# Gated cross-attention with an expert-memory FFN: a score from two weight loads, with K's high and low part in one matmul

## The chip, the cores and the metric

The kernel runs on one NeuronCore of a Trainium2 chip. The metric is the time of one execution on the device in microseconds (us), as the median of several runs. A profiled execution gives the trace that the rows below are from.

## The reference

For two batches of 512 queries and 1024 keys, width 1024, 32 heads of 128, everything in fp32:

```
q = layernorm(x) @ Wq ; k = ctx @ Wk ; v = ctx @ Wv        (per head)
score = q k^T / sqrt(128) + mask_bias                      (mask hides keys)
x = x + tanh(g_xattn) * (softmax(score + position_bias) @ v) @ Wo
x = x + tanh(g_ffn) * ffn(layernorm(x))
```

The mask says which keys of a batch are seen; with these inputs it is a window of keys, at most 160 wide in each batch. The FFN picks the best 8 of 256 memory slots for each token, mixes their values through a narrow bottleneck, and scales them by a gate that an uncertainty unit computes.

## The kernel before, in words

At its start the kernel looks at the mask and chooses one of three programs; with these inputs it is the one called tight, in which a head sees KW = 160 keys of each batch, 320 columns in all. The matmuls are fp32r, and each number is split into a high part (rounded, written by ScalarE's copy) and a low part (the rest, written by VectorE's subtraction, the helpers `less`, lines 1029 and 1030). A product is then three matmuls: high x high, high x low, low x high (`PASSES`, line 52).

The attention stage goes through 32 heads, unrolled, as five programs that run side by side (SyncE, GpSimd, VectorE, TensorE, ScalarE), one for each engine, in a hand-written order, tied by counting semaphores. One head g on TensorE (`head`, line 2262):

1. For each of T = 8 tiles of 128 queries (4 of each batch): `scores` (line 2224), three matmuls with Q^T's tile as the weights and 160 columns of K^T moving, into `score_half[t % 2]`, one of two PSUM banks; then three of the 24 matmuls of V's projection (`v_mms`, weights V, 320 columns, bank `turn_ps[0]`). Tile t >= 2 waits until VectorE has read tile t - 2 (`score_sb`).
2. K of the next head, 24 matmuls of 320 columns (`proj_ps[0]`).
3. V is turned (4 transposes into `score_half[0]`), then the probabilities in three groups of 4 transposes (`turn_p`, line 2240), into `turn_ps[0]`, `turn_ps[1]`, `score_half[1]`. The first group waits for batch 0's share, the second for batch 1's (`norm_done`).
4. Q of the next head, first half, 24 matmuls of 512 columns.
5. Probabilities x V (`pv`, line 2246), 8 matmuls of 512, into `head_ps` and `out_ps`.
6. Q of the next head, second half, 24 matmuls of 512.

VectorE's order in a head (`head`, line 1436): `score(g, t)` for t = 0 to 7, which adds the bias tile to the scores in PSUM, writes the sum to `probs_n` and its negated row maximum to `row` (one custom instruction and an accumulator read); behind score 0 the low part of Q's second half (`kq(g, 2)`, line 1030); behind score 1, in the first head only, the low part of the next K weight; behind score 5 `share_p(g, 0)` and behind score 7 `share_p(g, 1)`: four instructions (lines 1401 to 1408) that turn row sums into factors and multiply the probabilities by them. Then come the low parts of the next K, of V turned, of the turned probabilities, of the V weight, of Q's first half, of the head's output, and of the K and Q weights two heads on. In the last head, work for the FFN stands between these (`take_n`, the list `FILLS_N`).

ScalarE's order: the high part of Q's second half, an exponential for each tile with its row sum (`exp`, line 2934, waits for `score_sb`), a copy of V out of PSUM (`vT_all`, line 2941), and the high parts of all that is named above. GpSimd adds the mask to each bias tile of the next head (`L943`), two SBUF inputs. SyncE issues every load: bias tile t of the next head once score t is done (line 745), the weights when their low parts are made, and the store of a head's output.

After the attention stage the output projection runs in three sweeps over the heads, with the FFN's parts between them; the change doesn't touch this.

Before the change, `head_ps` and `turn_ps[1]` aren't used in step 1 at all.

Of the kernel before, what the change touches and what calls it, by code (L numbers as in the profile page):

```python
# [32 lines left out]
ALU = mybir.AluOpType  # L33
# [9 lines left out]
P = 128  # L43
# [5 lines left out]
NO_SCORE = 1.5e38  # L49
LEAST_SUM = 1e-30  # L50
HI, LO = 0, 1
# [4 lines left out]
def program(nc, x, ctx_in, bias, mask, g_xattn, g_ffn, Wq, Wk, Wv, Wo, ffn_Wq, ffn_Wr, ffn_keys, ffn_values,  # L56
# [6 lines left out]
    QT = S // P  # L63
# [6 lines left out]
    T = B * QT  # L70
# [9 lines left out]
    KW = 160  # L80
# [85 lines left out]
    qT_p = at("qT_p", (KQ_K[0] + 4 * KB, 8 * KB), [P, 2, B * S], F32R)  # L166
# [11 lines left out]
    kT_n = at("kT_n", part(KQ_K, 0, 3), [P, 2, TC], F32R)  # L178
    v_n = at("v_n", part(VV, 0, 4), [P, 2, VT_TILES, DH], F32R)
    bias_n = at("bias_n", (VV[0] + 4 * KB, 5 * KB), [P, T, KW])  # L180
# [16 lines left out]
    negmax_p, rowsum_p, safe_sum_p, recip_p, coef_p = (row[:, i, :] for i in range(5))  # L197
# [63 lines left out]
    with ExitStack() as stack:  # L261
# [5 lines left out]
        turn_ps = [bank("turn_ps0"), bank("turn_ps1")]  # L267
        head_ps = bank("head_ps")
        out_ps = bank("out_ps")
        score_half = [score_ps[:, 0:BANK], score_ps[:, BANK:]]  # L270
# [32 lines left out]
        ACC_ALL = ACC + [proj_ps[0], proj_ps[1], head_ps, out_ps]  # L303
        P_BANKS = [turn_ps[0], turn_ps[1], score_half[1]]
        V_TURNED = score_half[0]
        MID_ROWS = (slice(0, P // 2), slice(P // 2, P))
        N_TURN, N_QUERY, N_MISC = proj_ps, head_ps, out_ps
        N_UNITS = proj_ps
# [9 lines left out]
        def probs_tile(t):  # L318
            return probs_n[:, t % QT, t // QT * KW:(t // QT + 1) * KW]
# [24 lines left out]
        def sem(name):  # L344
            return stack.enter_context(nc.semaphore(name))
# [18 lines left out]
        went_on = {"sp": sem("went_on_sp"), "dve": sem("went_on_dve")}  # L364
# [19 lines left out]
        score_done = sem("score_done")  # L384
        score_sb = sem("score_sb")
# [7 lines left out]
        oT_lo = sem("oT_lo")  # L393
# [5 lines left out]
        scaled = sem("scaled")  # L399
        pool_out = sem("pool_out")  # L400
        norm_done = sem("norm_done")
        oT_out = sem("oT_out")
        oT_load = [sem(f"oT_load{i}") for i in range(4)]
        wo_load = [sem(f"wo_load{i}") for i in range(4)]
# [101 lines left out]
        for unit, tiles in enumerate(SWEEP_TILES):  # L506
            for tile in tiles:
                H_AT[tile] = len(order_n)
                t = tile % QT
                order_n += [(tile, [(hs_n[:, t, (c + k) * P:(c + k + 1) * P], P) for k in range(4)],  # L510
                             lambda p, t=t, c=c: hT[:, p, c:c + 4, t * P:(t + 1) * P], P, True) for c in (0, 4)]
# [489 lines left out]
        def _(dve):  # L1001
            V = nc.vector
# [362 lines left out]
            def attend_tight():  # L1365
                count[0], norms[0] = INIT_STEPS, 0

                def kq(g, part_):
                    dve.wait_ge(kq_hi, 3 * g + part_ + 1)
                    if part_ == 0:  # L1370
                        ins = less(kT_n[:, LO, :], proj_ps[0][:, 0:TC], kT_n[:, HI, :])
                    else:
                        cols = slice((part_ - 1) * S, part_ * S)
                        ins = less(qT_p[:, LO, cols], proj_ps[part_ % 2][:, :], qT_p[:, HI, cols], SCALE)
                    ins.then_inc(kq_lo, 1)
# [11 lines left out]
                def score(g, t):  # L1387
                    if t == 0:
                        dve.wait_ge(p_turned, TT * g)
                    dve.wait_ge(score_done, T * g + t + 1)  # L1390
                    dve.wait_ge(bias_masked, T * g + t + 1)

                    dve.sem_inc(went_on["dve"], 1)
                    V.tensor_tensor_reduce(probs_tile(t), score_half[t % 2][:, 0:KW], bias_n[:, t, :], -1.0, NO_SCORE,  # L1394
                                           ALU.add, ALU.min, negmax_p[:, t:t + 1]).then_inc(score_sb, 1)

                def share_p(g, b):

# [11 lines left out]
                def v_all(g):  # L1410
                    dve.wait_ge(v_hi, g + 1)
                    turned_v = V_TURNED.rearrange("p (t d) -> p t d", d=DH)
                    for b in range(B):
# [20 lines left out]
                        less(into[:, LO, :], raw_n[m], into[:, HI, :]).then_inc(weight_lo[m], 1)  # L1434

                def head(g, first, last):
                    for t in range(T):
                        score(g, t)
                        if t == 0:
                            kq(g, 2)  # L1440
                        if first and t == 1:
                            weight_n("k", 1)
                        if t == 5:
                            share_p(g, 0)
                    share_p(g, 1)
                    if first:
                        weight_n("q", 1)

                    def fill(n):
                        if last:  # L1450
                            for k in FILLS_N[n]:
                                take_n(k)

                    fill(0)
                    if not last:
                        kq(g + 1, 0)
                    v_all(g)
                    for n in range(TT):
                        pT_tile(g, n)
                    weight_n("v", g + 1)  # L1460
                    if last:
                        split_wo(0)
                    fill(1)
                    if not last:
                        kq(g + 1, 1)
                    out_n(g, 0)
                    out_n(g, 1)
                    weight_n("k", g + 2)
                    weight_n("q", g + 2)
                    if last:  # L1470
                        split_wo(1)
                    fill(2)
                    if last:
                        split_wo(2)
# [357 lines left out]
        def _(pe):  # L1832
# [10 lines left out]
            def split_product(dst, stationary, moving, chunks=(0,)):  # L1843
                return product(dst, [(stationary(a, c), moving(b, c)) for c in chunks for a, b in PASSES])
# [335 lines left out]
            def attend_tight():  # L2180
                def kq(g, n, bank_free):

                    part_, n = n // (3 * NC), n % (3 * NC)
                    if n == 0:
                        pe.wait_ge(weight_lo["q" if part_ else "k"], g + 1)
                        if bank_free[part_]:
                            pe.wait_ge(*bank_free[part_])
                    if part_ == 0:
                        mm = project(proj_ps[0], "k", ctxT_n, slice(0, TC), n)
                    else:  # L2190
                        mm = project_n(proj_ps[part_ % 2], wq_n[g % 2], xnT_p, slice((part_ - 1) * S, part_ * S), n)
                    if n == 3 * NC - 1:
                        mm.then_inc(kq_ps, 1)
# [30 lines left out]
                def scores(g, t, first):  # L2224
                    if t % QT == 0:
                        pe.wait_ge(kq_lo, 3 * g + 2 + t // QT)
                    if t == 0 and first:
                        pe.wait_ge(start_lo, 22)
                    if t >= 2:
                        pe.wait_ge(score_sb, T * g + t - 1)  # L2230
                    b = t // QT
                    split_product(score_half[t % 2][:, 0:KW], lambda a, c: qT_p[:, a, t * P:(t + 1) * P],
                                  lambda h, c: kT_n[:, h, b * KW:(b + 1) * KW]).then_inc(score_done, 1)

                def turn_v(g):
                    pe.wait_ge(vT_sb, g + 1)
                    pe.wait_ge(score_sb, T * g + T - 1)
                    turn_blocks(V_TURNED, [vT[:, k * P:(k + 1) * P] for k in range(VT_TILES)]).then_inc(v_turned, 1)

# [1108 lines left out]
```

## Time and profile before

| | us |
|---|---|
| runs, median of 3 | 1297.95 (1295.99 to 1298.06) |
| profiled execution, its own time | 1298.19 |
| span of the profiled execution | 1296.4 |
| TensorE matmuls busy | 1234.6 (95%) |
| VectorE / ScalarE / GpSimd busy | 768.6 (59%) / 587.3 (45%) / 192.1 (15%) |
| mean granted clock of TensorE | 0.979 of full |

The span is the time between the first and the last instruction in the trace; the execution's own time has some 1.8 us more around it. Engines: PE is TensorE's matmuls, PEld its weight loads, DVE VectorE, ACT ScalarE, POOL GpSimd, SP SyncE. Busy times overlap between engines, and matmuls overlap each other, so a matmul's duration in a row is longer than the distance to the next one. A chain's pieces, in contrast, lie end to end.

### The profile page before, as it was taken

Reading aid. Unit: us, or ns where it says so; the run is one execution under the profiler, and the core shown is the slowest. Engines: PE = TensorE matmul, PEld = TensorE weight load, DVE = VectorE, ACT = ScalarE, POOL = GpSimd, SP = SyncE. Lnnn points to the kernel's source line nnn. Section 1 sums busy time; section 2 is a strip of 40 time slices with the busy share of each in tenths; the row PEclk is TensorE's granted clock in tenths of the full one; section 3 lists DMA queues with packets and bytes.
Section 4 is the critical chain, followed back from the end, with each engine's and each line's share of the span. In section 5 each row is a group of like instructions: output and inputs, shape, how many; then the busy total and the mean of one; then the engine's idle time right before and its main releaser. Section 6 shows DMA issues by size and latency. Waiting matters only on the chain.

```text
span 1296.4 us, 19557 instructions
## 1 busy us (share of the span) xinstructions
PE 1234.6 (95%) x6719; PEld 1080.1 (83%) x6719; DVE 768.6 (59%) x1617; ACT 587.3 (45%) x1220; POOL 192.1 (15%) x283
## 2 busy tenths in 40 slices
PE   2799999999999999999999999899999999999986
PEld 2689889899899899899899899778888787788864
DVE  6666666766666666666666666532222573564466
ACT  2355555555555555555555555431111243353533
POOL 0112112112112112112112112000000041002022
PEclk9799999999999999999999999899999999999988
DMA  8244354354354454454464454765555566566623
GB/s 264 62 120 137 105 170 133 108 171 128 113 171 124 118 169 122 118 171 118 119 174 115 121 173 122 222 234 193 190 193 193 193 254 224 195 242 219 229 73 132
DMA packets 195760, 208.45 MB, mean 161 GB/s; under 512 B 14595, under 2 KB 146693, under 8 KB 195525
## 3 DMA queue, kind: packets, MB, share of 16 engines
q1 hardware_dynamic: 195652, 207.12, 51.0%
q8 instruction: 55, 0.90, 0.3%
q14 instruction: 53, 0.43, 0.1%
HBM read 169.33 MB, written 37.75 MB: 160 GB/s over the span
## 4 chain that ended last, share of the span: by engine, by line
PE 92%; DVE 4%; ACT 1%; DMA 1%; issue 1%; DVEq 0%; SPq 0%; ACTq 0%
PE proj_ps L2198 27%; PE turn_ps L2339 10%; PE score_ps L2339 9%; PE turn_ps L1849 9%; PE proj_ps L1849 9%; PE score_ps L1840 6%; PE proj_ps L2339 3%; PE turn_ps L1835 3%; PE score_ps L1835 3%; PE proj_ps L2381 2%; PE head_ps L2258 2%; PE out_ps L2258 2%; PE out_ps L2339 2%; PE head_ps L2339 2%; PE proj_ps L2317 1%; PE head_ps L2371 1%
## 5 line engine op out<-in xcount | busy, mean ns | idle before, releaser
L1029 DVE TENSOR_TENSOR wo_n<-wo_in,wo_n 128x1024 fp32r<-128x1024 f32 x96 | 127.0, 1324 | 219.2 <-ACT wo_n L2662 219.0
L943 POOL TENSOR_TENSOR bias_n<-bias_n,hide_n 128x160 f32<-128x160 f32 x256 | 141.4, 576 | 664.2 <-DMA bias_n<-in_fside_Bx32xSxS_dram 611.8
L2662 ACT ACTIVATE wo_n<-wo_in 128x1024 fp32r<-128x1024 f32 x96 | 101.7, 1059 | 255.5 <-PE out_ps L2339 139.6
L2198 PE MATMUL proj_ps<-xnT_p,wq 128*128 128x512 f32 x768 | 182.7, 394 | 1.4 <-DVE xnT_p L1029 1.4
L2198 PE MATMUL proj_ps<-xnT_p,wq_odd 128*128 128x512 f32 x768 | 181.3, 391 | 0.0
L2198 PEld LDWEIGHTS proj_ps<-xnT_p,wq 128*128 128x128 f32 x768 | 144.0, 189 | 31.5 <-DVE xnT_p L1029 1.8
L2198 PEld LDWEIGHTS proj_ps<-xnT_p,wq_odd 128*128 128x128 f32 x768 | 143.0, 188 | 29.3
L1849 PE MATMUL turn_ps<-ctxT_n,wv 128*128 128x320 f32 x768 | 164.7, 323 | 0.0
L1394 DVE CUSTOM_DVE_ANT_0 probs_n<-score_ps,bias_n 128x160 f32<-128x160 f32 x256 | 79.9, 321 | 125.5 <-PE score_ps L1840 66.2
L2938 ACT ACTIVATE probs_n<-probs_n,row 128x160 f32<-128x160 f32 x256 | 109.4, 428 | 95.1 <-DVE row L1394 94.9
L2339 PE MATMUL turn_ps<-wo_n,oT_in 128*128 128x512 f32 x576 | 148.9, 394 | 0.0
L2339 PE MATMUL score_ps<-wo_n,oT_in 128*128 128x512 f32 x576 | 146.3, 390 | 0.0
L2339 PEld LDWEIGHTS score_ps<-wo_n,oT_in 128*128 128x128 f32 x576 | 108.1, 188 | 22.9
L2662 ACT ACTIVATE qT_p<-proj_ps 128x512 fp32r<-128x512 f32 x64 | 38.2, 597 | 196.1 <-PE proj_ps L2198 196.1
L2339 PEld LDWEIGHTS turn_ps<-wo_n,oT_in 128*128 128x128 f32 x576 | 106.3, 188 | 22.6 <-issue 1.3
L1849 PE MATMUL proj_ps<-ctxT_n,wk 128*128 128x320 f32 x768 | 119.3, 312 | 1.4 <-DVE ctxT_n L1029 1.4
L1840 PE MATMUL score_ps<-kT_n,qT_p 128*128 128x160 f32 x768 | 118.7, 264 | 2.0 <-DVE row L1394 2.0
L1840 PEld LDWEIGHTS score_ps<-kT_n,qT_p 128*128 128x128 f32 x768 | 116.4, 190 | 4.8 <-issue 2.3
L1849 PEld LDWEIGHTS proj_ps<-ctxT_n,wk 128*128 128x128 f32 x768 | 115.3, 190 | 1.7 <-DVE ctxT_n L1029 1.7
L1849 PEld LDWEIGHTS turn_ps<-ctxT_n,wv 128*128 128x128 f32 x768 | 115.8, 192 | 0.0
L964 POOL TENSOR_SCALAR hs_n<-hs_n,scal 128x1024 f32<-128x1024 f32 x8 | 23.2, 2903 | 415.5 <-PE proj_ps L2317 415.5
L1030 DVE SCALAR_TENSOR_TENSOR qT_p<-proj_ps,qT_p 128x512 fp32r<-128x512 f32 x64 | 44.1, 689 | 50.6 <-ACT qT_p L2662 50.2
(237 smaller groups left out, 1630.1 us busy)
## 6 DMA issues: line engine op xcount, KB each, us to landing
wo_in<-in_L_xattn_Wo_dram SPq DMA_DIRECT2D x96, 512.0 KB, 4.3
oT_dram<-oT_n SPq DMA_DIRECT2D x64, 512.0 KB, 3.9
bias_n<-in_fside_Bx32xSxS_dram SPq DMA_DIRECT2D x256, 80.0 KB, 2.2
raw<-in_L_xattn_Wk_dram SPq DMA_DIRECT2D x32, 512.0 KB, 5.0
raw<-in_L_xattn_Wq_dram SPq DMA_DIRECT2D x32, 512.0 KB, 5.5
raw_v<-in_L_xattn_Wv_dram SPq DMA_DIRECT2D x32, 512.0 KB, 4.1
oT_in<-oT_dram SPq DMA_DIRECT2D x32, 512.0 KB, 4.0
oT_in<-oT_dram SPq DMA_DIRECT2D x64, 256.0 KB, 2.7
```

What stands on the lines that cost most here:

```text
L943: nc.gpsimd.tensor_tensor(bias_n[:, n, :], bias_n[:, n, :], hide_n[:, n, :], ALU.add).then_inc(bias_masked, 1)
L1029: return V.tensor_tensor(dst, src, hi.bitcast(F32), ALU.subtract)
L1030: return V.scalar_tensor_tensor(out=dst, in0=src, scalar=scale, in1=hi.bitcast(F32), op0=ALU.mult, op1=ALU.subtract)
L1394: V.tensor_tensor_reduce(probs_tile(t), score_half[t % 2][:, 0:KW], bias_n[:, t, :], -1.0, NO_SCORE, ALU.add, ALU.min, negmax_p[:, t:t + 1 ...
L1835: last = pe.transpose(dst[:, n * P:n * P + rows], blk, ident[0:rows, 0:rows])
L1840: mm = pe.matmul(dst, a, b, start=(n == 0), stop=(n == len(pairs) - 1))
L1849: return pe.matmul(dst[:, 0:cols.stop - cols.start], w[m][:, a, c * DH:(c + 1) * DH], src[:, b, c, cols], start=(n == 0), stop=(n == 3 * N ...
L2198: return pe.matmul(dst[:, 0:cols.stop - cols.start], weights[:, a, c * DH:(c + 1) * DH], src[:, b, c, cols], start=(n == 0), stop=(n == 3 ...
L2258: mm = pe.matmul(PV_BANKS[n // 2][:, :], v_n[:, a, 3 * (n // 2), :], pT_n[:, n, h, :], start=(n == 0 and (a, h) == PASSES[0]), stop=(n == ...
L2339: mm = pe.matmul(ACC_ALL[j][:, :], oT_in[:, k % 4, t // 2, a, t % 2 * P:(t % 2 + 1) * P], wo[k % 3][:, b, n * BANK:(n + 1) * BANK], start= ...
L2662: return A.activation(dst, src, ACT.Copy, scale=scale)
L2938: A.activation(probs_tile(t), probs_tile(t), ACT.Exp, bias=negmax_p[:, t:t + 1], scale=-1.0, accum_out=rowsum_p[:, t:t + 1]).then_inc(exp_ ...
```

## The change

Each tile's scores are made by two matmuls. The first has Q's high tile as weights and 320 moving columns, K high (160) and K low (160), and writes two halves of a bank; the second has Q's low tile as weights and moves K high (160) into the first half. VectorE has a new instruction for each tile, `add_low`, which adds the second half to the bias tile in place; `score` then waits for that (`low_added`) and adds the first half. `add_low` of tile t + 1 is issued ahead of `score` of tile t. Q's second half (`kq(g, 2)`) goes from behind score 0 to behind `add_low` 0. The scores rotate over four banks: the two of before, `turn_ps[1]` and `head_ps`. A tile waits on TensorE for the score four tiles back instead of two, and tile 3 for the low output part of the head before, which is read from `head_ps`.

```diff
+        SCORE_BANKS = [score_half[0], score_half[1], turn_ps[1][:], head_ps[:]]
...
+        low_added = sem("low_added")
...
                 def score(g, t):
                     if t == 0:
                         dve.wait_ge(p_turned, TT * g)
+                    dve.wait_ge(low_added, T * g + t + 1)
+
+                    dve.sem_inc(went_on["dve"], 1)
+                    V.tensor_tensor_reduce(probs_tile(t), SCORE_BANKS[t % 4][:, 0:KW], bias_n[:, t, :], -1.0, NO_SCORE,
+                                           ALU.add, ALU.min, negmax_p[:, t:t + 1]).then_inc(score_sb, 1)
+
+                def add_low(g, t):
                     dve.wait_ge(score_done, T * g + t + 1)
                     dve.wait_ge(bias_masked, T * g + t + 1)
-
-                    dve.sem_inc(went_on["dve"], 1)
-                    V.tensor_tensor_reduce(probs_tile(t), score_half[t % 2][:, 0:KW], bias_n[:, t, :], -1.0, NO_SCORE,
-                                           ALU.add, ALU.min, negmax_p[:, t:t + 1]).then_inc(score_sb, 1)
+                    V.tensor_tensor(bias_n[:, t, :], SCORE_BANKS[t % 4][:, KW:2 * KW], bias_n[:, t, :], ALU.add).then_inc(low_added, 1)
...
                 def head(g, first, last):
+                    add_low(g, 0)
                     for t in range(T):
+                        if t + 1 < T:
+                            if t == 0:
+                                kq(g, 2)
+                            add_low(g, t + 1)
                         score(g, t)
-                        if t == 0:
-                            kq(g, 2)
...
-                    if t >= 2:
-                        pe.wait_ge(score_sb, T * g + t - 1)
-                    b = t // QT
-                    split_product(score_half[t % 2][:, 0:KW], lambda a, c: qT_p[:, a, t * P:(t + 1) * P],
-                                  lambda h, c: kT_n[:, h, b * KW:(b + 1) * KW]).then_inc(score_done, 1)
+                    if t >= 4:
+                        pe.wait_ge(score_sb, T * g + t - 3)
+                    if t == 3 and g:
+                        pe.wait_ge(oT_lo, 2 * g - 1)
+                    own, bank = slice(t // QT * KW, (t // QT + 1) * KW), SCORE_BANKS[t % 4]
+                    pe.matmul(bank[:, 0:2 * KW], qT_p[:, HI, t * P:(t + 1) * P], kT_n[:, :, own], start=True, stop=False)
+                    pe.matmul(bank[:, 0:KW], qT_p[:, LO, t * P:(t + 1) * P], kT_n[:, HI, own], start=False, stop=True).then_inc(score_done, 1)
```

## Rows read from the trace of the kernel before

**Rows 1.** The page: busy us, share of the span, instructions.
```profile
PE 1234.6 (95%) x6719; PEld 1080.1 (83%) x6719; DVE 768.6 (59%) x1617; ACT 587.3 (45%) x1220; POOL 192.1 (15%) x283
```

**Rows 2.** The chain of waits, one head: start, length in us, what.
```profile
434.42 0.30 PE score_ps L1840 x3
434.71 0.48 PE turn_ps L1849 x3
...
440.61 3.52 PE proj_ps L1849 x24
444.12 0.44 PE score_ps L1835 x4
...
445.87 5.48 PE proj_ps L2198 x24
...
458.61 0.30 PE score_ps L1840 x3
```

**Rows 3.** Busy time by stretches, heads 1 to 30: length, engines, clock, DMA.
```profile
95.55:821.35 725.80, 725.80 (x4322) 658.85 (x4320) 483.53 (x1168) 388.67 (x928) 132.03 (x240) 1.00 0.49 140
```

**Rows 4.** Who waited for whom, PE, 62 to 835: us, times, longest.
```profile
PE score_ps L1840 <- DVE row L1394: 2.0, 1, 2.0
```

**Rows 5.** The timeline, PE: start, length, instructions (tiles 0 and 5).
```profile
434.25 0.46 PE L1840 MATMUL score_ps<-kT_n,qT_p 128*128 128x160 f32 x3
...
438.13 0.46 PE L1840 MATMUL score_ps<-kT_n,qT_p 128*128 128x160 f32 x3
```

**Rows 6.** Groups of instructions by form, VectorE: count, busy us, mean ns.
```profile
L1029 DVE TENSOR_TENSOR oT_n<-head_ps,oT_n 128x512 fp32r<-128x512 f32 x32 | 22.1, 692 | 18.7 <-ACT oT_n L2662 18.7
...
L1029 DVE TENSOR_TENSOR kT_n<-proj_ps,kT_n 128x320 fp32r<-128x320 f32 x32 | 15.7, 492 | 30.4 <-ACT kT_n L2662 30.4
```

**Rows 7.** The timeline, VectorE, same head: scores 5 to 7, both shares.
```profile
438.81 0.33 DVE L1394 CUSTOM_DVE_ANT_0 probs_n<-score_ps,bias_n 128x160 f32<-128x160 f32 x1 [0.45 <-PE score_ps L1840]
...
439.06 0.17 DVE L1401 TENSOR_SCALAR row<-row 128x4 f32<-128x4 f32 x1
...
440.42 0.32 DVE L1394 CUSTOM_DVE_ANT_0 probs_n<-score_ps,bias_n 128x160 f32<-128x160 f32 x1
...
440.66 0.32 DVE L1394 CUSTOM_DVE_ANT_0 probs_n<-score_ps,bias_n 128x160 f32<-128x160 f32 x1
...
441.74 0.49 DVE L1401 TENSOR_SCALAR row<-row 128x4 f32<-128x4 f32 x1 [0.76 <-ACT probs_n L2938]
...
442.85 0.98 DVE L1408 TENSOR_TENSOR probs_n<-probs_n,row 128x512 f32<-128x512 f32 x1
```

**Rows 8.** The timeline, weight loads, same head: second turn of probabilities.
```profile
444.73 0.47 PEld L1835 LDWEIGHTS turn_ps<-ident,probs_mid 128*128 128x128 f32 x4
```

**Rows 9.** The timeline, two other heads: first score, second share's last instruction.
```profile
603.61 0.46 PE L1840 MATMUL score_ps<-kT_n,qT_p 128*128 128x160 f32 x3
...
612.08 0.68 DVE L1408 TENSOR_TENSOR probs_n<-probs_n,row 128x512 f32<-128x512 f32 x1
...
748.77 0.46 PE L1840 MATMUL score_ps<-kT_n,qT_p 128*128 128x160 f32 x3
...
757.81 0.98 DVE L1408 TENSOR_TENSOR probs_n<-probs_n,row 128x512 f32<-128x512 f32 x1
```

**Rows 10.** The timeline, GpSimd: heads at 434.25 and at 603.61.
```profile
440.00 4.63 POOL L943 TENSOR_TENSOR bias_n<-bias_n,hide_n 128x160 f32<-128x160 f32 x8 [19.41 <-DMA bias_n<-in_fside_Bx32xSxS_dram]
...
609.93 1.95 POOL L943 TENSOR_TENSOR bias_n<-bias_n,hide_n 128x160 f32<-128x160 f32 x4 [0.94 <-DMA bias_n<-in_fside_Bx32xSxS_dram]
```

**Rows 11.** The chain of waits, first head: issue before tile 4; V turned.
```profile
72.69 0.14 issue
...
81.25 0.44 PE score_ps L1835 x4
```

**Rows 12.** The timeline, ScalarE, head at 434.25: V copied from PSUM.
```profile
441.62 0.63 ACT L2662 ACTIVATE vT<-turn_ps 128x256 f32<-128x256 f32 x2
```

**Rows 13.** The chain of waits, last head.
```profile
836.58 3.80 issue
```

## The prediction

> **What bounds the kernel now.** I read the page first: TensorE is busy for 95% of the span [rows 1]. The chain of waits, cut to one head of the attention stage, says what that busy time is: it stays on TensorE from one head's first score to the next, with no wait in it, and a head takes 24.19 us (434.42 to 458.61) [rows 2]. All 30 periods between the second head's start (95.55) and the last head's (821.35) are like this: 725.80 us, TensorE busy for all of it [rows 3]. TensorE's own wait list for the attention stage has one entry for a score, 2.0 us, in the first head [rows 4]. So whatever TensorE saves in a head is saved in the span, until another engine's answer comes too late. Which answer is nearest to that I read from the timelines of VectorE, ScalarE and TensorE in one head; I count time there from the head's first score matmul, S (434.25 in the head shown [rows 5]).
>
> **What TensorE saves.** Per tile there are three score matmuls of 160 columns (0.30 us) and three V matmuls of 320 (0.48 us), 0.775 us from tile to tile [rows 2]. What one matmul costs: K's 24 of 320 columns take 3.52 us, 0.146 each; Q's 24 of 512 take 5.48, 0.228 each; four transposes of 128 columns take 0.44, 0.110 each [rows 2]. From 512 to 320 the cost falls by 0.42 ns a column; by that line 128 columns would cost 0.066, and they cost 0.110. So short matmuls pay a floor, which I take to be the next weight load. A score matmul costs (0.775 - 3 x 0.146)/3 = 0.112: at the floor. The change makes of three weights two: 0.146 + 0.112 = 0.258 instead of 0.336, **0.078 us saved a tile, 0.62 a head**. The columns stay 480. The 320 moving columns come from two pieces of K; no row has that, so the bounds are: nothing saved if they cost two short matmuls (0.224), and 0.091 if they cost only columns (0.133). I take 0.078, from K's row.
>
> The columns of a matmul are the same ones before and after, and a rule that counts columns alone speaks against the change: the Trainium skill, "TensorE: Matmul & The Clock Gate", section "Back-to-back issue gap", gives N/2.4 + 2.5 ns for a gap, by which a tile would save 2.5 ns and the kernel 0.6 us. The rows above have 0.112 where columns alone make 0.067, so the rule is not taken for the sum; the same page's section on LDWEIGHTS (128 columns by 1.2 GHz, an estimate of 107 ns) is near the floor in the trace.
>
> **What VectorE gets.** One more instruction a tile, 256 in all: an add of 128x160 with one input from PSUM. The same kind takes 492 ns for 320 columns and 692 for 512 [rows 6], 1.04 ns a column, so 0.33 us for 160; the next instruction starts 0.08 before an end (two scores of 0.32 start 0.24 apart [rows 7]), so it occupies 0.245. Bounds: 0.17 (columns alone) and 0.33. An add and a score are 0.49 in a tile of 0.697: VectorE keeps the pace while tiles come in. What is moved: score t now stands behind the add of tile t+1, so it waits for the next tile's matmuls; the Q low part (0.69 long, as the 512 columns of rows 6) stands behind an add instead of a score. Behind them in VectorE's queue are the first share (weights of the softmax, batch 0), the last two scores and the second share; ScalarE's exponentials wait for the scores, SyncE's loads of the next bias too, and GpSimd's masking behind those (they come 0.7 to 1.1 late and are needed a head later, hidden). TensorE's own new waits hide: tile 4 asks for score 0 (done near S+2.0: add 0, Q low, add 1 and the score in a row from S+0.6; asked for at S+2.8), and tile 3 asks for the high-and-low output of the head before, copied 4 us earlier. ScalarE gets no instruction.
>
> **The tail is not hidden.** Now: the matmuls of a tile start 0.68 before VectorE's score of it (438.13 to 438.81 [rows 5, 7]); the first share starts at S+4.81, score 6 at S+6.17, the second share at S+7.49, ending S+9.58 [rows 7]. TensorE needs it for its second turn of probabilities, whose first weight load is at S+10.48 [rows 8], the matmul 0.11 behind it (0.110 a turn [rows 2]): 0.9 us to spare. After: tile 6 starts at 6 x 0.697 = S+4.18; the last matmul of a pair starts 0.15 behind the first, that of a triple 0.20 (0.30 for three [rows 2]), so 0.05 sooner, so its add starts at S+4.81; add 6 and score 5 are 0.49, and the first share starts at S+5.30, 0.49 later than now. Then comes add 7, 0.245, ahead of score 6. Everything behind is **0.73 later** against S: score 7, the exponentials and the second share. TensorE arrives 0.62 earlier. The spare of 0.9 becomes a wait.
>
> How long: in the 30 heads the second share ends between S+9.15 (head at 603.61) and S+10.02 (748.77) [rows 9], with a mean of 9.49 over the ends read in the same view. The spread comes from GpSimd: a share's big multiply takes 0.98 while it masks the next bias (440.00 to 444.63) and 0.68 once it has stopped (611.88, the multiply at 612.08) [rows 7, 9, 10]. Mean after: 9.49 + 0.73 = S+10.22. A TensorE matmul follows VectorE's end by 0.14 (the 0.14 of issue in the first head [rows 11]), or by 0.25 if its weight load of 0.11 is not ahead of the wait: S+10.36 to 10.47, against S+10.59 - 0.62 = 9.97 unhindered. So **a wait of 0.39 to 0.50, I take 0.45**, and of the 0.62 some 0.17 is left. V's turn is a nearer thing than it was, but not the later one: ScalarE's copy ends at S+8.00 here [rows 12], 0.73 later S+8.7, or 9.1 in a mean head, against an unhindered S+9.09; a wait there is inside the other. After the turns come 5.4 us of Q's matmuls, which cover what VectorE does late.
>
> By the Trainium skill, "SBUF — State Buffer", "Who interferes with whom", VectorE and GpSimd share a port pair as an exclusive lock; taken for the adds too, up to one masking (0.49) would come on top of the tail. The scores, with one input in PSUM like the adds, take 0.32 inside GpSimd's burst and 0.33 ahead of it [rows 7], so the sum has none of it.
>
> **First and last head.** In the first, TensorE stands for 2.0 us at tile 4 for score 2 [rows 4], as two banks hold two tiles and VectorE is held by a weight. With four banks it stands at tile 6 for the same score, at the same moment, with two tiles to go instead of four (at 0.78 a tile and more, as the stage's clock is lower there). VectorE then needs, from 72.36 (0.33 ahead of the 72.69 of [rows 11]): eight adds and scores 2.0, the first share 1.6, add 7 0.25, and 3.0 from score 6 to the second share's end (mean, S+6.53 to 9.49): 79.2. TensorE's second turn of probabilities could then start at 79.4; it starts at 82.1 (V's turn at 81.25 and two turns of 0.44 [rows 11]). I take 2.3 us, bounds 0.6 (as every head) and 2.7. In the last head the tail is 0.7 later but TensorE stands 3.80 us behind it for a load [rows 13]: nothing either way.
>
> **The sum.** 30 x 0.17 = 5.1, and 2.3: **7.4 us less**. The profiled execution has 1298.19 us around its span of 1296.4; the median of the runs is 1297.95, 0.24 less, and I take the difference from that: **1290.5 us**.
>
> **The rivals.** (a) *Most of it given back*, the forecast: waits of 0.3 to 0.6 a head, 1285 to 1294.5. (b) *The tail stays hidden*: GpSimd's bias, loaded later, leaves the shares alone, or the add is short; up to 30 x 0.62 + 2.5 = 21 us, 1277. Against it: even the earliest head (9.15 + 0.73 + 0.14 = 10.02) is past 9.97. (c) *VectorE's tail becomes the bound*, slower: place, the second turn of probabilities; the first share now runs from S+5.3, wholly in GpSimd's burst, and the second too, so that every head is like the latest, S+10.02 + 0.73: a wait of 0.98, 0.36 more than is saved, 30 x 0.36 - 2.3 = 8.5, 1306.5. It decides from a wait of 0.70 a head (0.62 + 2.3/30). For it: today's first share is often done before the burst is under way, as in the head at 434.25. Against it: GpSimd's last pair waits for loads that the late scores release, and so moves back with the share. (d) *The weight load is not what a score pays*: no saving on TensorE, the tail then 1.2 late (tile 6 at its present time, two adds, one score), ending S+10.69 against 10.48: 0.35 x 30 - 2.3 = 8, 1306. Against it is the transposes' 0.110.
>
> **How the numbers follow.** Chances: (a) 0.58, (b) 0.16, (c) 0.22, (d) 0.04. A measurement here can tell about 0.2% (2.6 us) from no change. (a) is faster by more than that but for 0.06; (b) is faster; of (c) 0.09 lies within 0.2% and 0.13 beyond; (d) is slower. Faster 0.68, within 0.15, slower 0.17. The range is 1281 to 1301; outside lie (b) below 1281, about 0.06, and (c) and (d) above 1301, about 0.12. (a) alone is 1285 to 1294.5.
>
> **What would show it.** Right: two score matmuls a tile on TensorE, 512 in all; tiles 0.70 apart; V and K as now; an idle entry of TensorE, on VectorE's probabilities, of 0.3 to 0.6 us in each head at the second turn; first share near S+5.3, second ending near S+10.2; period near 24.0. Wrong: no such entry (b); one above 0.7 (c); tiles still 0.775 apart (d); or adds over 0.4 us.

## The result, and the profile after

The changed kernel takes 1280.75 us (median of 5 runs, 1278.82 to 1283.29), the kernel before 1297.95: the ratio is 0.9871, with a 95% interval of 0.9857 to 0.9884. That is 17.2 us less where 7.4 was forecast, 0.25 us below the range's lower end of 1281. The profiled execution's span is 1278.9 us, 17.5 less than before.

The page (busy us, share of the span, instructions), against [rows 1]: TensorE has 256 matmuls and 19 busy us less, VectorE 256 instructions and 57 busy us more.

```profile
PE 1215.6 (95%) x6463; PEld 1058.0 (83%) x6463; DVE 825.2 (65%) x1873; ACT 586.4 (46%) x1220; POOL 187.6 (15%) x283
```

Busy time by stretches: the start, the first head and heads 1 to 30. Columns: length, PE, PEld, DVE, ACT, POOL, granted clock, DMA share, GB/s.

```profile
0.00:67.43 67.43, 35.23 (x163) 29.84 (x163) 43.65 (x92) 19.42 (x32) 4.97 (x16) 0.87 0.51 156
67.43:93.47 26.04, 24.37 (x138) 21.38 (x136) 20.50 (x49) 15.85 (x34) 5.64 (x8) 1.00 0.45 130
93.47:803.99 710.52, 710.11 (x4082) 640.53 (x4080) 537.50 (x1408) 388.03 (x928) 127.21 (x240) 1.00 0.49 143
```

The 30 middle heads took 725.80 us [rows 3] and take 710.52: 15.28 of the 17.5 are here, 0.51 a head. The first head went from 28.01 (67.54 to 95.55) to 26.04, 1.97 less; 0.1 at the start and 0.1 behind the attention stage make up the rest.

The chain of waits in a head with nothing late (start, length, what), tiles 0 and 1:

```profile
93.63 0.14 PE score_ps L2243
93.85 0.48 PE turn_ps L1858 x3
94.33 0.15 PE score_ps L2243
94.55 0.48 PE turn_ps L1858 x3
95.03 0.15 PE turn_ps L2243
```

A tile takes 0.70 (93.63 to 94.33, 94.33 to 95.03), in place of 0.775 [rows 2]. Heads without a wait take 23.60 (117.05 to 140.65 by the first score), 0.593 less than before. But the mean of the 30 is 710.52/30 = 23.684: 0.084 a head is waited. In the head at 353.70 it is 0.51, and the chain leaves TensorE at tile 6:

```profile
358.06 0.15 PE turn_ps L2243
358.20 0.09 PE turn_ps L2244
...
358.56 0.32 DVE probs_n L1395
...
359.83 0.98 DVE probs_n L1414
360.81 0.23 DVE bias_n L1401
...
361.32 0.30 ACT probs_n L2949
...
361.75 0.52 ACT probs_n L2949 x2
362.29 0.53 DVE row L1407
...
363.51 0.61 DVE probs_n L1414
364.12 0.04 issue
364.16 0.66 PE turn_ps L1844 x4
```

This is the tail that the prediction describes, in its order: score 5, first share, add 7, the last scores and exponentials, second share, and TensorE's second turn of probabilities behind it. TensorE's wait list shows much less than this costs (us in total, times, longest):

```profile
PE turn_ps L2243 <- DVE row L1395: 1.0, 1, 1.0
PE turn_ps L1844 <- DVE probs_n L1414: 0.7, 3, 0.3
PE proj_ps L2207 <- DVE wq_odd L1031: 0.3, 1, 0.3
```

It gives 0.7 us in three waits at the second turn; the periods give 30 x 0.084 = 2.5. By the periods 11 of the 30 heads lose 0.07 to 0.51 us and the others 0.02 at most. A short wait is hidden in the modelled ends of matmuls (four transposes took 0.66 above instead of 0.44), so small waits have to be read from the distance between heads.

VectorE's timeline in the head at 425.03 (compare [rows 7], whose head starts at 434.25), and TensorE's matmuls of tile 6:

```profile
429.23 0.31 PE L2243 MATMUL turn_ps<-kT_n,qT_p 128*128 128x320 f32 x1
429.38 0.24 PE L2244 MATMUL turn_ps<-kT_n,qT_p 128*128 128x160 f32 x1
```

```profile
429.65 0.33 DVE L1401 TENSOR_TENSOR bias_n<-turn_ps,bias_n 128x160 f32<-128x160 f32 x1
...
430.13 0.17 DVE L1407 TENSOR_SCALAR row<-row 128x4 f32<-128x4 f32 x1
...
431.49 0.32 DVE L1401 TENSOR_TENSOR bias_n<-head_ps,bias_n 128x160 f32<-128x160 f32 x1
431.72 0.32 DVE L1395 CUSTOM_DVE_ANT_0 probs_n<-turn_ps,bias_n 128x160 f32<-128x160 f32 x1
...
433.93 0.98 DVE L1414 TENSOR_TENSOR probs_n<-probs_n,row 128x512 f32<-128x512 f32 x1
```

The add starts 0.42 behind tile 6's first matmul (429.23 to 429.65); it is 0.32 to 0.33 long, and the next score starts 0.23 behind one (431.49 to 431.72), as forecast. The first share starts at S+5.10, where 5.30 was forecast.

### The profile page after: what moved, and what is told of

Same layout as the page of the kernel before. It is cut to its first block, busy times and chain, and to the rows that moved or that the text cites. A ratio compares the mean times of both kernels' runs of the same rounds, so it can differ in the third digit from the quotient of the medians.

```text
span 1278.9 us, 19525 instructions
## 1 busy us (share of the span) xinstructions
PE 1215.6 (95%) x6463; PEld 1058.0 (83%) x6463; DVE 825.2 (65%) x1873; ACT 586.4 (46%) x1220; POOL 187.6 (15%) x283
## 4 chain that ended last, share of the span: by engine, by line
PE 90%; DVE 5%; ACT 2%; DMA 1%; issue 1%; DVEq 0%; SPq 0%; ACTq 0%
PE proj_ps L2207 27%; PE turn_ps L2350 10%; PE score_ps L2350 10%; PE turn_ps L1858 9%; PE proj_ps L1858 8%; PE proj_ps L2350 3%; PE turn_ps L1844 3%; PE score_ps L1844 3%; PE proj_ps L2392 2%; PE head_ps L2269 2%; PE out_ps L2269 2%; PE out_ps L2350 2%; PE head_ps L2350 2%; PE score_ps L2243 1%; PE proj_ps L2328 1%
## 5 line engine op out<-in xcount | busy, mean ns | idle before, releaser
L945 POOL TENSOR_TENSOR bias_n<-bias_n,hide_n 128x160 f32<-128x160 f32 x256 | 136.9, 559 | 653.0 <-DMA bias_n<-in_fside_Bx32xSxS_dram 601.0
L1401 DVE TENSOR_TENSOR bias_n<-score_ps,bias_n 128x160 f32<-128x160 f32 x128 | 41.2, 322 | 71.6 <-PE score_ps L2244 63.3
L1031 DVE TENSOR_TENSOR pT_n<-turn_ps,pT_n 64x512 fp32r<-64x512 f32 (+1 forms) x96 | 65.9, 686 | 1.5
L2673 ACT ACTIVATE pT_n<-turn_ps 64x512 fp32r<-64x512 f32 (+1 forms) x96 | 53.5, 591 | 1.2 <-PE turn_ps L1844 0.7
```

What stands on the lines that cost most here:

```text
L945: nc.gpsimd.tensor_tensor(bias_n[:, n, :], bias_n[:, n, :], hide_n[:, n, :], ALU.add).then_inc(bias_masked, 1)
L1031: return V.tensor_tensor(dst, src, hi.bitcast(F32), ALU.subtract)
L1401: V.tensor_tensor(bias_n[:, t, :], SCORE_BANKS[t % 4][:, KW:2 * KW], bias_n[:, t, :], ALU.add).then_inc(low_added, 1)
L2673: return A.activation(dst, src, ACT.Copy, scale=scale)
```

## The experiments

All times are medians; each ratio is to the kernel before, run on the same chip, with its 95% interval. S is the first score matmul of a head. "Mean" is over the 30 middle heads.

### The hand-over from TensorE to VectorE

The largest miss in the tail is the distance from a tile's first matmul to VectorE's answer: 0.42 for the add, where the prediction carried over 0.62 from the score's 0.68.

```diff
 def score(g, t):
     ...
-    dve.sem_inc(went_on["dve"], 1)
     ...
 def add_low(g, t):
     ...
     dve.wait_ge(bias_masked, T * g + t + 1)
+    dve.sem_inc(went_on["dve"], 1)
     V.tensor_tensor(bias_n[:, t, :], ...)
```

> The kernel after, with VectorE's bookkeeping signal (a semaphore increment of its sequencer) moved from score to add_low, where it stands between the wait for TensorE and the add; everything else is as in the kernel after (1280.75 us). It asks why VectorE starts 0.42 us behind a tile's first score matmul in the changed kernel and 0.68 in the kernel before, where I had forecast 0.62. Theory: that signal between a wait and an instruction costs about 0.2 us and the new add stands in front of it. Then adds start about 0.62 behind the tile's first matmul, the first share at S+5.3 and the second share ends 0.2 later (mean S+10.1), TensorE waits some 0.25 us a head instead of 0.09: about 1286 us. Rival: the custom instruction itself starts later than a plain add, or three matmuls end later than two. Then adds still start at 0.42, and the time is that of the kernel after, 1280 to 1282.

Measured: 1282.82 us, ratio 0.9892 (0.9877 to 0.9907). The add of tile 0 starts 0.56 behind the first matmul (402.60 to 403.16):

```profile
402.60 0.31 PE L2243 MATMUL score_ps<-kT_n,qT_p 128*128 128x320 f32 x1
```

```profile
403.16 0.32 DVE L1401 TENSOR_TENSOR bias_n<-score_ps,bias_n 128x160 f32<-128x160 f32 x1 [1.86 <-PE score_ps L2244]
```

So the signal costs 0.14, not 0.2. The second share ends 0.11 later in the mean (S+10.01), heads take 23.75, 0.07 more, and the time is between the two theories' values. The mechanism is there; it explains 0.14 of the 0.26. For the other side of it the signal was moved in the kernel before:

```diff
 def score(g, t):
+    dve.sem_inc(went_on["dve"], 1)
     dve.wait_ge(score_done, T * g + t + 1)
     dve.wait_ge(bias_masked, T * g + t + 1)
-    dve.sem_inc(went_on["dve"], 1)
     V.tensor_tensor_reduce(...)
```

> The kernel before, with VectorE's signal ahead of the score's waits instead of between them and the score. One look for the distance from a tile's first score matmul to VectorE's score (0.68 us now). Theory: the signal between a wait and an instruction costs what the run with the signal in front of the add showed (0.42 became 0.56): the distance is 0.54. Rival: what an instruction waits behind doesn't matter for the custom one: 0.68. The time is that of the kernel before either way (heads of 24.19 us).

Measured: heads of 24.19 us, one run of 1294.6. The score starts 0.50 behind the first matmul (406.56 to 407.06) at tile 0 and at tile 5, where it was 0.64 and 0.68:

```profile
407.06 0.32 DVE L1393 CUSTOM_DVE_ANT_0 probs_n<-score_ps,bias_n 128x160 f32<-128x160 f32 x1 [1.80 <-PE score_ps L1839]
```

The custom instruction does the same: 0.14 (tile 0) to 0.18 (tile 5) is the signal. The remaining 0.50 to 0.42 comes from the next run, in which a plain add waits for three matmuls: 0.50 as well. So the kind of instruction plays no part, and pair against triple is 0.08.

### One part alone

```diff
-pe.matmul(bank[:, 0:2 * KW], qT_p[:, HI, ...], kT_n[:, :, own], start=True, stop=False)
+pe.matmul(bank[:, 0:KW], qT_p[:, HI, ...], kT_n[:, HI, own], start=True, stop=False)
+pe.matmul(bank[:, KW:2 * KW], qT_p[:, HI, ...], kT_n[:, LO, own], start=False, stop=False)
```

> The kernel after, with only the 320-column matmul undone: Q high meets K high and K low in two matmuls of 160 columns into the two halves, and the third as before. VectorE's add, its order and the four banks stay. Theory: the saving of TensorE is the one weight load less (0.078 us a tile). Then tiles are 0.775 apart again, a head takes 24.19 us with no wait (the second share ends near S+10.5 in the middle of its spread against a need near S+10.5, so single waits of 0.1 or 0.2), and the kernel takes 15 to 19 us more than the kernel after: 1296 to 1299. Rival: part of the gain was the banks or the order of VectorE: then it takes 1290 or less.

Measured: 1297.35 us, ratio 1.0001 (0.9989 to 1.0013): with the add, its order and the four banks, but one matmul and its weight load more, nothing of the 17.2 us is left. Tiles of the head at 433.12 are 0.78 apart:

```profile
433.12 0.23 PE L2243 MATMUL score_ps<-kT_n,qT_p 128*128 128x160 f32 x1
433.19 0.28 PE L2244 MATMUL score_ps<-kT_n,qT_p 128*128 128x160 f32 x1
433.30 0.28 PE L2245 MATMUL score_ps<-kT_n,qT_p 128*128 128x160 f32 x1
433.90 0.24 PE L2243 MATMUL score_ps<-kT_n,qT_p 128*128 128x160 f32 x1
```

The columns are 480 a tile in both kernels, so what the pair saves is one weight load with its matmul. Each matmul brings its own load (6463 of both on the changed kernel's page), and no run separates the load from a fixed cost of the matmul itself; that it is the load is the prediction's reading. The Trainium skill, "TensorE: Matmul & The Clock Gate", "Back-to-back issue gap", gives N/2.4 + 2.5 ns for a matmul by itself, by which, as an estimate, the two would be 2.5 ns a tile apart; the runs have 0.075 us. The same section says that in a stream of weight loads and matmuls both set the spacing, and that the formula is too low for few columns. So the section didn't speak against the change, though the prediction took it so, and the trace agrees with it: 0.110 us at 128 columns [rows 2], where the formula makes an estimate of 0.056. The mean head takes 24.26, 0.06 above 24.19, as VectorE's later tail (second share S+10.35) reaches TensorE in some heads: these 1.9 us nearly use up the 2.4 that the first head still gains (25.63 in place of 28.01).

```diff
 # in the kernel before
-if t >= 2: pe.wait_ge(score_sb, T * g + t - 1)
+if t >= 4: pe.wait_ge(score_sb, T * g + t - 3)
+if t == 3 and g: pe.wait_ge(oT_lo, 2 * g - 1)
-split_product(score_half[t % 2][:, 0:KW], ...)
+split_product(SCORE_BANKS[t % 4][:, 0:KW], ...)
```

> The kernel before, with the scores rotating over four banks and nothing else of the change: three score matmuls a tile, no add. Theory: the 17.2 us are 15.3 from the pair of matmuls in 30 heads and 2 from the banks in the first head, where TensorE had stood 2.0 us for a bank. Then the heads still take 24.19 us, the first head some 1.5 to 2 us less, in all about 1296 us. Rival: the banks free TensorE elsewhere too (a bank's hand-over hidden in the matmuls' spacing): then tiles are closer than 0.775 and the time is 1290 or less.

Measured: 1293.74 us, ratio 0.9978 (0.9969 to 0.9987). Heads 1 to 30 still take 24.19; the first takes 24.95 instead of 28.01, 3.1 less, where 1.5 to 2 were expected. Its wait for a bank fell from 2.0 us [rows 4] to this entry:

```profile
PE turn_ps L1841 <- DVE row L1395: 0.4, 1, 0.4
```

The rest of the 3.1 goes with the clock. In the kernel before, TensorE stands for 2.0 us, and behind that, tiles start 1.28 and 1.44 us apart (73.67, 74.95, 76.39) in place of 0.775; the granted clock from 74.00 to 75.50 is 0.50, the level of 1.2 GHz, and 0.94 in the whole head. With four banks it is 1.00 in the whole first head.

In the changed kernel the first head has a clock of 1.00 too, though TensorE stands for 1.0 us at tile 6, and takes 26.04. That is 1.1 more than with the banks alone: 0.6 at tile 6, and twice about 0.5 behind the second share, once for the share itself and once for VectorE's low part of the Q weight, which in this head is next in its queue. The shorter tiles give 0.6 of it back.

```profile
79.04 1.51 DVE L1031 TENSOR_TENSOR wq_odd<-raw,wq_odd 128x1024 fp32r<-128x1024 f32 x1
```

```profile
79.17 0.66 PE L1844 MATMUL turn_ps<-ident,probs_mid 128*128 128x128 f32 x4 [0.33 <-DVE probs_n L1414]
...
80.60 5.78 PE L2207 MATMUL proj_ps<-xnT_p,wq_odd 128*128 128x512 f32 x24 [0.34 <-DVE wq_odd L1031]
```

### What holds the tail

```diff
 if t == 5:
-    share_p(g, 0)
 ...
+share_p(g, 0)
 share_p(g, 1)
```

> The kernel after, with the first share moved from behind score 5 to behind score 7. Theory: the tail that meets TensorE is the queue on VectorE, first share and then add 7 and two scores ahead of the last exponential. With the share moved, score 7 is issued near S+5.8 in place of S+7.3, the first share runs while ScalarE does the last exponentials, the second ends near S+9.0 to 9.4, TensorE waits in none of the 30 heads, and each takes 23.60 us: 2.5 us less than the kernel after, about 1278 us. Rival: TensorE's waits come from something else (V's copy, the first turn of probabilities waiting for the later first share): then the time is 1281 or more, with a wait at the first turn.

Measured: 1279.71 us, ratio 0.9864 (0.9849 to 0.9879). Score 7 is at S+5.85 as expected, but the second share still ends at S+9.88 in the mean, up to 10.46, and heads take 23.73. The theory's end of 9.0 to 9.4 fell. The timeline of the head at 403.02, VectorE and GpSimd, shows why:

```profile
409.90 0.98 DVE L1414 TENSOR_TENSOR probs_n<-probs_n,row 128x512 f32<-128x512 f32 x1
410.80 0.45 DVE L1407 TENSOR_SCALAR row<-row 128x4 f32<-128x4 f32 x1
...
411.88 0.98 DVE L1414 TENSOR_TENSOR probs_n<-probs_n,row 128x512 f32<-128x512 f32 x1
```

```profile
409.20 4.46 POOL L945 TENSOR_TENSOR bias_n<-bias_n,hide_n 128x160 f32<-128x160 f32 x7 [0.97 <-DMA bias_n<-in_fside_Bx32xSxS_dram]
```

Both shares now lie whole inside GpSimd's burst here, and both big multiplies are at their long value. What the queue gained, the burst took: 1279.71 is no difference clear of noise from 1280.75. It goes both ways, as the one instruction of GpSimd beside the second multiply takes 0.93, where those beside neither share take 0.49:

```profile
412.28 0.93 POOL L945 TENSOR_TENSOR bias_n<-bias_n,hide_n 128x160 f32<-128x160 f32 x1
```

Two runs remove the burst, one by leaving the mask out of 159 of the 160 columns, one by moving it:

```diff
-nc.gpsimd.tensor_tensor(bias_n[:, n, :], bias_n[:, n, :], hide_n[:, n, :], ALU.add)
+nc.gpsimd.tensor_tensor(bias_n[:, n, 0:1], bias_n[:, n, 0:1], hide_n[:, n, 0:1], ALU.add)
```

> The kernel after, with GpSimd adding the mask to one column of each bias tile instead of 160: keys outside the mask then count in the softmax, so this part of the computation is left out. Theory: the spread of the second share's end (S+9.57 to 10.41) is GpSimd's masking in the way of the shares' instructions with two SBUF inputs. Then every share takes about 1.36 us, the second ends near S+9.5 in every head, TensorE waits in none, and the kernel takes 2.5 us less than the kernel after, about 1278 us. Rival: the spread comes from loads or from ScalarE: then the ends still spread over 0.8 us and the time is 1280 to 1282.

Measured: 1276.34 us, ratio 0.9842 (0.9826 to 0.9857). Every head takes 23.60, the first share lasts 1.44 (S+5.11 to 6.55), the second ends at S+9.48 (9.46 to 9.74). All 64 big multiplies take 0.68 or 0.69, where the changed kernel has 24 of 0.97 or 0.98; one of them:

```profile
426.73 0.68 DVE L1414 TENSOR_TENSOR probs_n<-probs_n,row 128x512 f32<-128x512 f32 x1
```

```diff
 for n in range(T):
+    if n == 0 and g:
+        pool.wait_ge(norm_done, B * g)
     pool.wait_ge(bias_in[n], DMA * (g + 1))
     nc.gpsimd.tensor_tensor(bias_n[:, n, :], bias_n[:, n, :], hide_n[:, n, :], ALU.add)
```

> The kernel after, with GpSimd waiting for the second share of the head before it masks the next head's bias: the eight instructions move behind the shares, nothing is left out. Theory: both shares are then free of GpSimd, the second ends near S+9.5, TensorE waits in none of the 30 heads (23.60 each), and the masking (4 us from S+9.5) is done a dozen us before the next head needs it; VectorE's instructions there take their second input from PSUM, or have time. 2.5 us less than the kernel after, about 1278. Rival: the burst then slows VectorE's other instructions with two SBUF inputs (the V weight's low part) and a wait appears elsewhere: 1281 or more.

Measured: 1275.36 us, ratio 0.9841 (0.9822 to 0.9859), the same to 1 us as with the masking left out. Busy time of heads 1 to 30 (columns as above), and GpSimd's burst in the head at 420:

```profile
89.70:797.70 708.00, 708.00 (x4082) 641.05 (x4081) 526.40 (x1408) 387.73 (x928) 108.89 (x240) 1.00 0.49 144
```

```profile
429.63 3.63 POOL L947 TENSOR_TENSOR bias_n<-bias_n,hide_n 128x160 f32<-128x160 f32 x8 [19.97 <-DVE probs_n L1416]
```

The stretch is 708.00 = 30 x 23.60, so TensorE waits nowhere in it. The burst itself is 0.45 an instruction instead of 0.58 [rows 10], as nothing of VectorE's holds it up either. Both moved together:

> The kernel with the masking behind the shares (e8) and the first share behind score 7 (e2) together. Theory: e2 gained nothing because it put both shares into GpSimd's burst; without the burst the shares take 1.36 each, the second ends near S+8.9, earlier than in any run so far, and the heads stay at 23.60, as TensorE alone sets them: the time of e8, 1274 to 1278. Rival: the late end in e2 came from the order itself: then the second share ends later than S+9.4 here too.

(The edit is e8's and e2's.) Measured: 1274.61 us, ratio 0.9826 (0.9807 to 0.9845). The shares take 1.36 each (404.25 to 405.61 to the next), the second ends at S+8.90, heads stay at 23.60:

```profile
404.25 0.17 DVE L1409 TENSOR_SCALAR row<-row 128x4 f32<-128x4 f32 x1
...
405.61 0.16 DVE L1409 TENSOR_SCALAR row<-row 128x4 f32<-128x4 f32 x1
...
406.36 0.69 DVE L1416 TENSOR_TENSOR probs_n<-probs_n,row 128x512 f32<-128x512 f32 x1
```

So e2's late end was the burst and not its order. e8 and e11 are about 22 us faster than the kernel before; between the two their intervals overlap. Against the changed kernel (0.9857 to 0.9884) e11's interval lies lower and e8's touches it, so what shows the gain is the heads: 2.5 us in the middle 30, 0.9 in the first (25.16 in e8).

### What the order and the banks are for

```diff
-add_low(g, 0)
 for t in range(T):
-    if t + 1 < T:
-        if t == 0:
-            kq(g, 2)
-        add_low(g, t + 1)
+    add_low(g, t)
     score(g, t)
+    if t == 0:
+        kq(g, 2)
```

with two banks (e6: also `SCORE_BANKS[t % 2]` and the wait of before) and with four (e9):

> The kernel after on two score banks, with each tile's add right ahead of its own score and Q's low part behind score 0, as in the kernel before; TensorE waits for the score two tiles back. Theory: with two banks the pair's saving needs VectorE to hand each bank back inside 1.4 us, and behind Q's low part it can't: score 1 starts near S+2.0, ends near S+2.4, and tile 3, due at S+2.1, waits some 0.3 us in each head. Then heads take about 23.9 to 24.0, the first head keeps its 2 us wait, and the kernel takes 1287 to 1292. Rival: the four banks only pay in the first head: heads take 23.6 to 23.7 and the kernel some 1283.

> The kernel after with its four banks, but each tile's add right ahead of its own score, and Q's low part behind score 0. It asks what cost e6 (two banks and this order, 1312 us, heads of 24.60) so much more than the 0.3 us a head that I gave it. Theory: the order, not the banks. A score that waits for the add right ahead of it starts 0.50 after it, not 0.24, so VectorE needs 0.755 a tile against TensorE's 0.70; the first share starts near S+5.5, the second ends near S+10.8 to 10.9, TensorE waits 0.9 to 1.0 at the second turn, heads take 24.5 to 24.6, and the kernel takes 1306 to 1311 (the first head's bank wait is shorter than in e6). Rival: the two banks cost it: then heads are back near 23.7 and the time near 1282.

Measured: e6 1312.17 us, ratio 1.0120 (1.0104 to 1.0137), heads of 24.60; e9 1311.49 us, ratio 1.0116 (1.0098 to 1.0134), heads of 24.59. The forecast for e6 missed by 20 us: it had priced the banks and not the order. VectorE's timeline in e9:

```profile
439.51 0.33 DVE L1401 TENSOR_TENSOR bias_n<-score_ps,bias_n 128x160 f32<-128x160 f32 x1 [1.72 <-PE score_ps L2242]
440.01 0.33 DVE L1395 CUSTOM_DVE_ANT_0 probs_n<-score_ps,bias_n 128x160 f32<-128x160 f32 x1 [0.17 <-DVE bias_n L1401]
...
440.86 0.32 DVE L1401 TENSOR_TENSOR bias_n<-score_ps,bias_n 128x160 f32<-128x160 f32 x1
441.36 0.33 DVE L1395 CUSTOM_DVE_ANT_0 probs_n<-score_ps,bias_n 128x160 f32<-128x160 f32 x1 [0.18 <-DVE bias_n L1401]
441.61 0.32 DVE L1401 TENSOR_TENSOR bias_n<-turn_ps,bias_n 128x160 f32<-128x160 f32 x1
```

A score that needs the add right ahead of it starts 0.50 behind it, against 0.24 where another tile's is ahead of it: 0.75 a tile, more than TensorE's 0.70. The first share starts at S+5.58 and the second ends at S+10.88. That alone turns the change into a loss of 14.5 us against the kernel before. And with the order kept, but two banks:

> The kernel after on two score banks, with the adds one tile ahead as they are. Theory: TensorE's tile t+2 waits for score t, which stands behind the add of tile t+1, which waits for tile t+1's matmuls: 0.42 + 0.24 + 0.32 + 0.1 = about 1.1 us from tile t+1's start to tile t+2's, against 0.70. Six tiles a head wait 0.4: heads of 25.5 to 26, 1340 to 1355 us. Rival: VectorE hands the banks back in time, heads 23.7, about 1283 us; then the four banks buy nothing.

Measured: 1375.98 us, ratio 1.0595 (1.0571 to 1.0619), heads of 26.66, worse than the ranges given (1340 to 1355, 25.5 to 26). TensorE's timeline, tiles 3 and 4:

```profile
447.65 0.41 PE L2241 MATMUL score_ps<-kT_n,qT_p 128*128 128x320 f32 x1 [0.17 <-DVE row L1395]
...
448.88 0.39 PE L2241 MATMUL score_ps<-kT_n,qT_p 128*128 128x320 f32 x1 [0.27 <-DVE row L1395]
```

From the second tile on, tiles are 1.11 to 1.35 apart in nearly every head (these two, 1.23), where 1.1 was expected: the look-ahead of one tile and two banks wait for each other in turn. Two banks don't let the adds be ahead, and four do; three were not tried.

## Why the prediction was wrong in size

The direction and TensorE's saving were right, and a head that waits does so where it was forecast, behind the second share. The step that failed is "a wait of 0.39 to 0.50, I take 0.45, and of the 0.62 some 0.17 is left". Measured: a wait of 0.084, and of 0.593 some 0.509 is left. By the prediction's own signs (no idle entry of 0.3 to 0.6 in each head, a period of 23.68 instead of 24.0, a second share that ends at S+9.90 instead of 10.2) this is rival (b). Three terms of the wait were too large: where the first share starts, what GpSimd adds behind it, and how soon TensorE follows VectorE.

- **TensorE's saving** (0.078 a tile, 0.62 a head): 0.075 and 0.593. The undone pair (e5) shows that it is all of the gain in the middle heads. The 320 columns in two pieces cost what K's cost, 0.146 (0.15 in the chain).
- **The add** (0.245 of VectorE's time): 0.24. GpSimd's burst didn't lengthen it, as forecast.
- **The first share's start** (S+5.30): 5.10, 5.11 in the mean. The hand-over of 0.62 was carried over from the score, which has a signal behind its wait; the add has none. Shown by e1, e7 and e5: 0.14 to 0.18 from the signal, 0.08 from pair against triple (I had 0.05). This is 0.2 of the error.
- **From the first share to score 6** (1.94): 1.94 in the mean (S+5.11 to 7.05).
- **From score 6 to the second share's end** (2.96): 2.85 (S+7.05 to 9.90). By e3 and e8, GpSimd's burst adds 0.42 in all to the tail of the changed kernel (9.90 against 9.48). In the kernel before it added more: the only head without a burst, the last, ends its second share at S+8.92 and the others in the mean at 9.49, 0.57. The first part of the tail moved later, the burst less so. So the tail is 0.41 later than before, not 0.73. That this difference of 0.15 is the shift of the burst against the shares was not tested by itself. The last head has no burst in either kernel, and there the tail is 0.54 later (8.92 to 9.46), which is 0.73 less the 0.19 of the first share's start.
- **VectorE's end to TensorE** (0.14 to 0.25): a head loses time once the second share ends behind S+9.90 (10.41 costs 0.51, 10.16 costs 0.27, 9.96 costs 0.07), where the forecast had 9.77. This is 0.13. The hand-over was taken from an issue of 0.14 in the first head; the matmul follows the share by 0.04 (364.12 to 364.16 above), and unhindered it starts at S+9.99.
- Together: 10.22 - 9.77 = 0.45 became 9.90 - 9.90 = 0 in the mean. With the ends spread over 9.57 to 10.41, the heads behind 9.90 still cost 0.084. A wait is the mean of what is late, not what the mean is late. With the forecast's terms every head was late and the two are the same; with the measured ones they are not.
- **The first head** (2.3, bounds 0.6 and 2.7): 1.97. The second turn of probabilities came as forecast (79.17; 79.4 forecast). Behind it Q's matmuls stood about 0.5 for the low part of their weight, for which the prediction had no term. **The last** (nothing): 0.1 with what follows.
- The sum by the measured terms: 30 x 0.509 + 1.97 + 0.2 = 17.4, against 5.1 + 2.3.

Of the rivals, (b), the hidden tail, is nearest: it gave 21 us at most, and 0.084 a head is missing from it. Of the two causes it named, the add wasn't short, and the burst did less in the shares but didn't leave them alone. The evidence held against it (the earliest head, 9.15 + 0.73 + 0.14 = 10.02, already past 9.97) rested on two of these oversized terms. (c) and (d) are excluded by the waits and by e5.

## What to carry to other kernels

Short matmuls pay a floor that doesn't depend on their columns (0.110 us at 128, 0.112 at 160): two that share a stationary tile can become one with both moving parts side by side, if another engine has room to add the parts and enough PSUM banks to be late by a tile. When an instruction is put in front of a queue, take the hand-over from an instruction that waits in the same way, and look what stands between its wait and itself. A slack that is used up should be priced head by head against its spread, and if the spread is another engine's burst, moving the burst is worth more than moving the queue: here one wait on GpSimd gave the 2.5 us of the middle heads and 0.9 of the first. The medians are further apart (1280.75 and 1275.36), but in the profiled executions 2.9 of the difference lie ahead of the first head (67.43 and 64.54), where nothing was changed.

## What the runs showed of the hardware that I had not expected

- A semaphore increment of VectorE's own sequencer, between a wait and an instruction, delays it by 0.14 us (add 0.42 to 0.56, score 0.64 to 0.50) and by 0.18 at tile 5; ahead of the wait it costs nothing that shows (0.50, as for the add of e5, which has no signal).
- Two VectorE instructions of 128x160 start 0.50 us apart where the second waits for the first by a semaphore and reads what it wrote, and 0.24 where it doesn't; which of the two it is, no run separates.
- VectorE's instructions with two inputs in SBUF and GpSimd's hold each other up: 0.98 against 0.68 us for 128x512, and GpSimd's 0.93 against 0.49 for the one beside it (in the mean one starts each 0.58 against 0.45). The Trainium skill, "GPSIMD Engine Reference", "Key points", says that contention comes with two SBUF inputs or a two-port mode; the trace agrees, as the adds and scores, with one input in PSUM, stay at 0.31 to 0.33 throughout.
- Executions differ at the very start: the first score matmul comes at 67.43 and 67.54 us in the two kernels' profiles and at 64.01 in e4's, where the first 24 matmuls of K take 3.80 us; they take 5.33 in the kernel before. The granted clock is what differs, with nothing changed there: 1.00 in e4 (36.00 to 39.60), 0.67 in the kernel before (36.00 to 41.20). TensorE had waited 1.41 us just ahead of that in both, so what sets the two apart stays open. Over all runs the first score comes at 64.01 to 69.94. A few us of a single span are of this kind, so heads were compared, not spans.
